# Reordering the hand-written step lists of all four engines in the front part of a hybrid RWKV / gated FFN / Mamba block

## The chip, the cores and the metric

The kernel runs on one core of a Trainium2 chip. The metric is device time in microseconds (us) of one execution. The core has five engines that run their own instruction streams and meet only at semaphores: TensorE (PE in the rows; PEld is its weight load), VectorE (DVE), ScalarE (ACT), GpSimd (POOL) and SyncE (SP, which here only issues transfers).

## The reference

Four sequences of 512 positions with 128 channels, all float32. The block is three parts with residuals:

```python
x = x + attn_a(layernorm(x))          # RWKV time mix, then channel mix
x = x + ffn(layernorm(x))             # down(silu(gate) * up), int weights / 127
x = attn_b(x)                         # x + mamba(layernorm(x))
x = x + ffn(layernorm(x))             # the same FFN again

# attn_a: h = ln(x); k, v, sr = products of mixes of h and h shifted by one
#   wkv: running maximum p and sums aa, bb over time, out = (e1*aa + e2*v) / (e1*bb + e2)
#   x += (sr * wkv) @ att_ow;  h = ln(x)
#   x += sigmoid(h_mix @ f_rw) * (square(relu(h_mix @ f_kw)) @ f_vw)
# mamba: xi, z = split(xn @ in_proj); xc = silu(conv4(xi)); dt, B, C = projections of xc
#   h[t] = exp(dt*A) * h[t-1] + (dt*xc) * B[t];  y = sum over 16 states of h*C
#   out = ((y + xc*D_skip) * silu(z)) @ out_proj
```

## The kernel before

The program has two parts. The **front** takes every sequence from the load to the inputs of Mamba's recurrence: first norm, time mix, channel mix, first FFN, Mamba's input projections, convolution, dt, B and C. The **loop** then runs 64 units, 16 states for each of the four sequences (called q, 0 to 3), each a scan on VectorE over 128 x 1024 elements; the later steps of each sequence (output projection, last norm, second FFN) lie between the units.

In the front every step works on one whole sequence, that is on a tile of 128 x 512 or two of them, and is a small Python function, `step(q)`, that issues semaphore waits and then a few instructions. Each engine has an order written out by hand: a tuple of `(step, unit)` pairs that a loop calls one after the other. An engine runs its list strictly in that order, so a step whose inputs are late holds up everything behind it on its engine. The waits count by sequence (`wait_ge(k_out, q + 1)`), and so the four sequences of one step stand in the order 0, 1, 2, 3 in every list.

The steps of which the text below speaks, with their lines in the kernel before:

- TensorE: `turn1` to `turn4` (L303, four transposes of 128 x 128 after each norm), `key_product`, `value_product`, `receptance_product` (L309, with the weights `att` and `other`), `added` (L309 with `minus_eye`, subtracts the running maximum from the keys), `numerator` (L309 with `eye`), `att_output` (L355, L357), `first_keys` and `more_keys` (L363, L364), `first_down` (L316 with `ffn`), `gate0` to `gate2` (L400) and `up0` to `up2` (L405), `inputs` (L415, L416), `gates` (L420, L421), `x_projection` (L426, L427), `dt_late_half` (L431), `dt_first_half` (L436).
- ScalarE: `key_weights`, `value_weights`, `receptance_weights` (L644, L645: they split the three weight matrices), `other_weights` (L659 and L662; its second part waits for the FFN weights' load), `first_h` (L667), `first_norm` (L705), `second_h` (L715), `begin_conv`, `conv_silu` (L784), `take_low` (L789), `take_bc` (L794), `take_stack` (L798), `second_part` (L802), `softplus` (L806).
- VectorE: `normalise1` to `normalise4` (L942), `running_max` (L966), `out_difference` (L971), `finish_wkv` (L1015), `mix_keys` (L1027), `convolve` (L1085, six instructions for a sequence), `first_rest` and `second_rest` (L1092, L1096), `first_drive_input` (L1100).
- GpSimd: `root1` to `root4` (L1269 to L1275, the reciprocal root for each norm), `second_difference` (L1314), `add_streams`, `own_part` and others.

Between front and loop stands one hand-over for all four sequences. VectorE waits `dt_made >= 4` (all four `softplus`), clears two columns (L1175) and starts the loop's first product; TensorE waits for `dt_made` and for `stack3 >= 4` (all four `second_rest`). SyncE's queue stores B and C of all four sequences (after each `take_bc`) before it loads the first row of them for the loop.

Of the kernel before, what the change touches and what calls it, by code (L numbers as in the profile page):

```python
# [74 lines left out]
def build(nc, x_in, vec_in, att_in, fkw_in, frw_in, fvw_in, ffn_in, inp_in, xpj_in, dtw_in, outp_in,  # L75
          ident_in, sel_in, out):
    with ExitStack() as ctx:
# [63 lines left out]
        def hidden_tile(i, q, j):  # L141

            if i == 1 and q == B - 1:
# [43 lines left out]
        stats_turn, var_turn = itertools.count(1), itertools.count(1)  # L187
# [10 lines left out]
        v_weighed, b_summed, a_summed, num_own, num_kept, den_kept, den_made, den_ln, den_inv, num_made, num_scaled = (  # L198
            sem(n) for n in ("v_weighed", "b_summed", "a_summed", "num_own", "num_kept", "den_kept", "den_made",
                             "den_ln", "den_inv", "num_made", "num_scaled"))  # L200
        wkv_made, att_out = sem("wkv_made"), sem("att_out")
        x_att, x_plus, rec_out, rec_tanh, val_out, chan = (
            sem(n) for n in ("x_att", "x_plus", "rec_out", "rec_tanh", "val_out", "chan"))
# [6 lines left out]
        xn_made, xi_out, conv_begun, z_out, z_silu, conv, conv_done, xc_made = (  # L210
            sem(n) for n in ("xn_made", "xi_out", "conv_begun", "z_out", "z_silu", "conv", "conv_done", "xc_made"))
# [83 lines left out]
        def _(pe):  # L295
# [174 lines left out]
            for step, unit in (  # L470
                    (turn1, 0), (turn1, 1), (key_product, 0), (value_product, 0), (key_product, 1), (added, 0),
                    (value_product, 1), (added, 1), (turn1, 2), (turn1, 3), (receptance_product, 0),
                    (value_product, 2), (key_product, 2), (numerator, 0), (value_product, 3), (key_product, 3),
                    (receptance_product, 1), (att_output, 0), (added, 2), (numerator, 1), (added, 3), (turn2, 0),
                    (att_output, 1), (receptance_product, 2), (first_keys, 0), (numerator, 2), (more_keys, 0),
                    (turn2, 1), (receptance_product, 3), (channel_receptance, 0), (channel_values, 0),
                    (first_keys, 1), (numerator, 3), (att_output, 2), (more_keys, 1), (turn3, 0), (att_output, 3),
                    (gate0, 0), (channel_receptance, 1), (up0, 0), (turn2, 2), (gate1, 0), (channel_values, 1),
                    (gate2, 0), (up1, 0), (first_keys, 2), (up2, 0), (turn2, 3), (more_keys, 2), (first_down, 0),
                    (channel_values, 2), (first_keys, 3), (channel_receptance, 2), (turn4, 0), (turn3, 1),  # L480
                    (more_keys, 3), (inputs, 0), (gate0, 1), (channel_receptance, 3), (up0, 1), (turn3, 2),
                    (gates, 0), (gate0, 2), (gate1, 1), (up0, 2), (channel_values, 3), (x_projection, 0), (gate1, 2),
                    (up1, 1), (dt_late_half, 0), (up1, 2), (dt_first_half, 0), (turn3, 3), (gate2, 1), (up2, 1),
                    (gate2, 2), (up2, 2), (gate0, 3), (up0, 3), (first_down, 1), (gate1, 3), (first_down, 2),
                    (gate2, 3), (up1, 3), (up2, 3), (turn4, 1), (first_down, 3), (turn4, 2), (inputs, 1), (inputs, 2),
                    (gates, 1), (turn4, 3), (gates, 2), (inputs, 3), (x_projection, 1), (gates, 3), (dt_late_half, 1),
                    (x_projection, 2), (dt_late_half, 2), (dt_first_half, 1), (x_projection, 3), (dt_first_half, 2),
                    (dt_late_half, 3), (dt_first_half, 3)):
                step(unit)
# [134 lines left out]
        def _(act):  # L624
# [183 lines left out]
            for step, unit in (  # L808
                    (minus_weights, 0), (key_weights, 0), (other_weights, 0), (value_weights, 0), (first_h, 0),
                    (receptance_weights, 0), (first_norm, 0), (first_h, 1), (first_norm, 1), (copy_values, 0),  # L810
                    (first_norm, 2), (exp_kept, 0), (exp_under, 0), (exp_added, 0), (copy_values, 1), (exp_added, 1),
                    (exp_over, 0), (exp_under, 1), (exp_over, 1), (first_h, 2), (exp_kept, 1), (receptance, 0),
                    (first_h, 3), (ln_denominator, 0), (copy_values, 2), (invert, 0), (first_norm, 3),
                    (copy_values, 3), (ln_denominator, 1), (exp_kept, 2), (receptance, 1), (take_attention, 0),
                    (exp_added, 2), (exp_under, 2), (invert, 1), (exp_under, 3), (exp_over, 2), (exp_added, 3),
                    (exp_over, 3), (exp_kept, 3), (second_h, 0), (take_attention, 1), (receptance, 2),
                    (first_positive, 0), (first_squares, 0), (second_positive, 0), (second_h, 1), (second_squares, 0),
                    (receptance, 3), (channel_tanh, 0), (ln_denominator, 2), (invert, 2), (ln_denominator, 3),
                    (first_positive, 1), (invert, 3), (take_attention, 2), (first_squares, 1), (third_norm, 0),
                    (second_positive, 1), (second_squares, 1), (silu0, 0), (take_attention, 3), (second_h, 2),  # L820
                    (silu1, 0), (channel_tanh, 1), (silu2, 0), (first_positive, 2), (first_squares, 2), (second_h, 3),
                    (second_positive, 2), (second_squares, 2), (first_positive, 3), (channel_tanh, 2),
                    (fourth_norm, 0), (third_norm, 1), (first_squares, 3), (skip_weights, 3), (second_positive, 3),
                    (begin_conv, 0), (channel_tanh, 3), (silu0, 1), (third_norm, 2), (second_squares, 3),
                    (keep_gate, 0), (silu1, 1), (silu0, 2), (conv_silu, 0), (take_stack, 0), (take_low, 0),
                    (silu1, 2), (take_bc, 0), (second_part, 0), (softplus, 0), (third_norm, 3), (silu2, 1),
                    (silu2, 2), (silu0, 3), (silu1, 3), (silu2, 3), (fourth_norm, 1), (fourth_norm, 2),
                    (begin_conv, 1), (begin_conv, 2), (keep_gate, 1), (fourth_norm, 3), (keep_gate, 2),
                    (conv_silu, 1), (begin_conv, 3), (take_low, 1), (take_stack, 1), (conv_silu, 2), (keep_gate, 3),
                    (take_bc, 1), (take_bc, 2), (take_low, 2), (conv_silu, 3), (second_part, 1), (take_stack, 2),  # L830
                    (softplus, 1), (take_low, 3), (second_part, 2), (take_bc, 3), (take_stack, 3), (softplus, 2),
                    (second_part, 3), (softplus, 3)):
                step(unit)
# [76 lines left out]
        def _(dve):  # L910
# [8 lines left out]

            def stats_of(k, src, q):

                for n in range(NB):
# [520 lines left out]
```

## Time and profile before

| | us |
|---|---|
| median of 3 runs (405.4 to 405.6) | 405.44 |
| profiled execution: its own time | 406.12 |
| its span, first to last instruction | 404.3 |
| from the span's start to the clearing of the two columns (L1175) | 168.59 |
| from there to the end of the span (the loop and the last steps) | 235.71 |

Busy time in the whole span: TensorE 333.3 us (82%), VectorE 339.5 (84%), GpSimd 253.3 (63%), ScalarE 229.5 (57%). Between the span and the execution's time lie 1.8 us. The busy shares are averages over the front and the loop, whose limits differ; the stages are read apart below.

### The profile page before, as it was taken

Reading aid. Unit: us, or ns where it says so; the run is one execution under the profiler, and the core shown is the slowest. Engines: PE = TensorE matmul, PEld = TensorE weight load, DVE = VectorE, ACT = ScalarE, POOL = GpSimd, SP = SyncE. Lnnn points to the kernel's source line nnn. Section 1 sums busy time; section 2 is a strip of 40 time slices with the busy share of each in tenths; the row PEclk is TensorE's granted clock in tenths of the full one; section 3 lists DMA queues with packets and bytes.
Section 4 is the critical chain, followed back from the end, with each engine's and each line's share of the span. In section 5 each row is a group of like instructions: output and inputs, shape, how many; then the busy total and the mean of one; then the engine's idle time right before and its main releaser. Section 6 shows DMA issues by size and latency. Waiting matters only on the chain.

```text
span 404.3 us, 3888 instructions
## 1 busy us (share of the span) xinstructions
PE 333.3 (82%) x1156; PEld 170.9 (42%) x1156; DVE 339.5 (84%) x514; ACT 229.5 (57%) x353; POOL 253.3 (63%) x185
## 2 busy tenths in 40 slices
PE   0799699999999888668657786678878888699987
PEld 0345457867647532123222342233424434335366
DVE  6699976585674686399999999989999999999673
ACT  2799559755762398845353453558535476445521
POOL 4553751632012300269999997999989999899610
PEclk9999899999999999559999998999999999999999
DMA  8200000000000000413333332233333153323001
GB/s 261 100 1 0 0 2 1 2 1 2 0 8 1 0 0 14 163 61 103 96 104 105 116 116 81 78 101 99 114 104 92 69 152 106 116 54 113 1 2 53
DMA packets 17575, 26.18 MB, mean 65 GB/s; under 512 B 1801, under 2 KB 6418, under 8 KB 17554
## 3 DMA queue, kind: packets, MB, share of 16 engines
q1 hardware_dynamic: 16210, 24.79, 20.0%
q10 hardware_dynamic: 1344, 1.14, 0.9%
q8 instruction: 9, 0.15, 0.2%
q14 instruction: 12, 0.10, 0.1%
HBM read 24.61 MB, written 1.31 MB: 64 GB/s over the span
## 4 chain that ended last, share of the span: by engine, by line
PE 35%; DVE 27%; issue 13%; ACT 11%; POOL 10%; DMA 2%; ACTq 0%; POOLq 0%; DVEq 0%
DVE SCR L1154 14%; DVE SCR L1142 7%; PE PS L309 7%; PE PS L316 7%; ACT PS L854 4%; POOL SCR L1350 4%; POOL XI L1350 2%; DMA ffn_int<-in_ffn_dram 2%; PE PS L405 2%; PE PS L530 2%; POOL SCR L1365 2%; PE PS L400 2%; PE PS L363 1%; PE PS L364 1%; PE PS L436 1%
## 5 line engine op out<-in xcount | busy, mean ns | idle before, releaser
L1154 DVE TENSOR_TENSOR_SCAN SCR<-PS,SCR 128x1024 f32<-128x1024 f32 x64 | 144.9, 2280 | 1.2 <-POOL SCR L1365 1.2
L854 ACT ACTIVATE PS<-DT,nega 128x511 f32<-128x511 f32 x128 | 83.1, 681 | 92.7 <-DVE SCR L1154 92.4
L1350 POOL TENSOR_TENSOR SCR<-SCR,PP 128x1024 f32<-128x1024 f32 x43 | 101.4, 2368 | 11.1 <-DVE SCR L1154 11.1
L530 PE MATMUL PS<-SCR,eye 128*128 128x512 f32 x176 | 85.1, 608 | 7.9 <-POOL SCR L1350 7.8
L1142 DVE TENSOR_TENSOR SCR<-DU,PS 128x1024 f32<-128x1024 f32 x48 | 57.5, 1199 | 1.3 <-PE PS L517 1.3
L1365 POOL TENSOR_TENSOR SCR<-DU,XI 128x512 f32<-128x512 f32 x32 | 41.0, 1281 | 25.6 <-DMA XI<-bc_rows 25.6
L530 PEld LDWEIGHTS PS<-SCR,eye 128*128 128x128 f32 x176 | 33.2, 194 | 41.3 <-issue 26.2
L1350 POOL TENSOR_TENSOR XI<-SCR,PP 128x1024 f32<-128x1024 f32 x20 | 47.5, 2383 | 2.5 <-DVE SCR L1154 2.5
L517 PE MATMUL PS<-H,sel 128*128 128x512 bf16 x48 | 19.8, 413 | 32.0 <-DVE SCR L1142 30.5
L1269 POOL TENSOR_SCALAR rstd<-moments 128x4 f32<-128x4 f32 x19 | 4.3, 224 | 58.4 <-DVE moments L930 57.5
L530 PE MATMUL PS<-XI,eye 128*128 128x512 f32 x80 | 39.6, 619 | 1.2 <-POOL XI L1350 1.2
L517 PEld LDWEIGHTS PS<-H,sel 128*128 128x128 bf16 x48 | 4.7, 97 | 61.7 <-DVE SCR L1142 58.1
L1275 POOL TENSOR_TENSOR rstd<-rstd,power 128x4 f32<-128x4 f32 (+1 forms) x19 | 24.7, 1299 | 1.6
L530 PEld LDWEIGHTS PS<-XI,eye 128*128 128x128 f32 x80 | 15.8, 201 | 15.4 <-issue 11.8
L303 PE MATMUL PS<-eye,SCR 128*128 128x128 f32 x64 | 10.4, 295 | 13.8 <-DVE SCR L942 13.8
L316 PEld LDWEIGHTS PS<-ffn,SCR 128*128 128x128 f32 x168 | 19.6, 192 | 3.3 <-issue 1.4
L316 PE MATMUL PS<-ffn,SCR 128*128 128x128 f32 x168 | 20.2, 277 | 0.2 <-DVE SCR L1056 0.2
L1085 DVE SCALAR_TENSOR_TENSOR XC<-XI,vec,XC 128x512 f32<-128x512 f32 x24 | 16.8, 749 | 1.0 <-ACT XC L774 0.7
L303 PEld LDWEIGHTS PS<-eye,SCR 128*128 128x128 f32 x64 | 8.0, 150 | 20.3 <-issue 13.5
L942 DVE TENSOR_SCALAR SCR<-X,moments,rstd 128x128 f32<-128x128 f32 x48 | 14.1, 358 | 2.5 <-POOL rstd L1275 2.5
L926 DVE BATCH_NORM_STATS2 stats<-X 128x6 f32<-128x128 f32 x60 | 13.0, 280 | 3.2 <-DMA X<-in_x_dram 2.8
L309 PE MATMUL PS<-H,att 128*128 128x512 f32 x24 | 14.2, 676 | 1.5 <-ACT H L667 0.8
(169 smaller groups left out, 585.0 us busy)
## 6 DMA issues: line engine op xcount, KB each, us to landing
PP<-bc_rows SPq DMA_DIRECT2D x64, 256.0 KB, 3.2
XI<-bc_rows SPq DMA_DIRECT2D x16, 256.0 KB, 3.3
out_dram<-X SPq DMA_DIRECT2D x3, 256.0 KB, 3.7
ffn_int<-in_ffn_dram ACTq DMA_DIRECT2D x1, 576.0 KB, 8.5
X<-in_x_dram SPq DMA_DIRECT2D x2, 256.0 KB, 3.7
X<-in_x_dram ACTq DMA_DIRECT2D x2, 256.0 KB, 6.0
sel<-in_sel_dram SPq DMA_DIRECT2D x1, 512.0 KB
att<-in_att_dram SPq DMA_DIRECT2D x1, 256.0 KB, 6.6
```

Of the source, the lines that this page charges most:

```text
L303: last = nc.tensor.transpose(blocks(first_bank[k == 5][q])[:, n, :], blocks(src)[:, n, :], ident)
L309: last = mm(dst, w, src, start=(start and j == 0), stop=(j == len(terms) - 1), skip_group_check=True)
L316: last = mm(blocks(dst)[:, n, :], blocks(src)[:, n, :], w, start=(j == 0), stop=(j == len(srcs) - 1), skip_group_check=True)
L517: mm(bank_b, sel[:, s, :], ST[g], start=True, stop=True).then_inc(b_spread, 1)
L530: last = mm(bank_y[:, h, :], ident, term_ring[n % TERMS][:, h, :], start=False, stop=(n % NS == NS - 1), skip_group_check=True)
L854: last = activation(decay_ring[n % 2][:, h, 1:T], DT[g][:, h, 1:T], ACT.Exp, scale=nega[:, NS * h + s:NS * h + s + 1])
L1085: last = ve.scalar_tensor_tensor(out=XC[q][:, h, :], in0=XI[q][:, h, tap:tap + T], scalar=v(CONVW + TAPS * h + tap), in1=XC[q][:, h, :], o ...
L1142: ve.tensor_tensor(drive_ring[r], DU[n // NS][:], bank_b.unsqueeze(1).to_broadcast([P, DH, T]), ALU.mult).then_inc(driven, 1)
L1154: ve.tensor_tensor_scan(flat(state_ring[r]), flat(decay_ring[r % 2]), flat(drive_ring[r]), 0.0, ALU.mult, ALU.add).then_inc(scanned, 1)
L1275: gp.tensor_tensor(rstd[q][:, 0:m, :], rstd[q][:, 0:m, :], power[:, 0:m, :], ALU.pow).then_inc(rstd_made[k], 1)
L1350: gp.tensor_tensor(term_ring[n % TERMS], state_ring[r], c_ring[r].unsqueeze(1).to_broadcast([P, DH, T]), ALU.mult).then_inc(weighed, 1)
L1365: made = gp.tensor_tensor(drive_ring[APART][:, h, :], DU[g][:, h, :], b_ring[i % 2], ALU.mult)
```

## The change

The four tuples of `(step, unit)` pairs, those of TensorE, ScalarE, VectorE and GpSimd, are replaced by permutations of themselves. The steps are the same and so are their instructions; the loop's code is the same. Four semaphores with which VectorE waited for its own earlier instruction (`den_kept`, `num_scaled`, `chan`, `conv`) become one, `vector_part`, whose counts are noted down as the list is walked, since with one counter for several kinds of step the number to wait for depends on the order.

```diff
+            parts = {}
+            def part_made(last, key):
+                last.then_inc(vector_part, 1)
+                parts[key] = next(part_turn)
...
             def denominator(q):
-                dve.wait_ge(den_kept, q + 1)
+                dve.wait_ge(vector_part, parts["den_kept", q])
...
             for step, unit in (
-                    (turn1, 0), (turn1, 1), (key_product, 0), (value_product, 0), (key_product, 1), (added, 0),
+                    (turn1, 0), (key_product, 0), (turn1, 1), (turn1, 2), (key_product, 1), (added, 0),
...
-                    (minus_weights, 0), (key_weights, 0), (other_weights, 0), (value_weights, 0), (first_h, 0),
+                    (minus_weights, 0), (key_weights, 0), (value_weights, 0), (first_h, 0), (other_weights, 0),
```

The first place is ScalarE at the start of the program. `H0` is written by `first_h` 0, which TensorE's first product reads; the row `ffn<-ffn_int` is the second part of `other_weights`. Before:

```order
L644 ACTIVATE other<-att,rest_mix 128x128
L645 ACTIVATE att<-att,vec 128x128
L659 ACTIVATE att<-att 128x128
L662 ACTIVATE ffn<-ffn_int 128x384 x3
L644 ACTIVATE other<-att,rest_mix 128x128
L645 ACTIVATE att<-att,vec 128x128
L667 ACTIVATE H0<-PS0,vec 128x512
```

and with the change (all lines are one further down):

```order
L645 ACTIVATE other<-att,rest_mix 128x128
L646 ACTIVATE att<-att,vec 128x128
L645 ACTIVATE other<-att,rest_mix 128x128
L646 ACTIVATE att<-att,vec 128x128
L668 ACTIVATE H0<-PS0,vec 128x512
L660 ACTIVATE att<-att 128x128
L663 ACTIVATE ffn<-ffn_int 128x384 x3
L668 ACTIVATE H1<-PS1,vec 128x512
```

`first_h` 0 has moved from behind `other_weights` to ahead of it.

The second place is TensorE in the time mix, at `turn2` 0 (the row `PS0<-eye,SCR`), which waits for VectorE's `normalise2` 0. Before, `added` 2, `numerator` 1 and `added` 3 stand ahead of it, and `att_output` 1 (`PS1<-U1,eye` and `PS1<-att,SCR`, four times each) behind it:

```order
L309 MATMUL PS2<-PP2,minus_eye 128x512
L309 MATMUL PS1<-SCR,eye 128x512 x2
L309 MATMUL PS3<-PP3,minus_eye 128x512
L303 MATMUL PS0<-eye,SCR 128x128 x4
L355 MATMUL PS1<-U1,eye 128x128
L357 MATMUL PS1<-att,SCR 128x128
```

With the change `numerator` 1, `receptance_product` 3 and `numerator` 2 stand ahead of it:

```order
L310 MATMUL PS1<-SCR,eye 128x512 x2
L310 MATMUL PS3<-H3,att 128x512
L310 MATMUL PS3<-H3,other 128x512
L310 MATMUL PS2<-SCR,eye 128x512 x2
L304 MATMUL PS0<-eye,SCR 128x128 x4
L356 MATMUL PS1<-U1,eye 128x128
L358 MATMUL PS1<-att,SCR 128x128
```

`receptance_product` 2 and 3 and `numerator` 2, which stood behind `turn2` 0, now stand ahead of it. Behind `att_output` 1 came `receptance_product` 2 and then `first_keys` 0; now `first_keys` 0 follows at once.

The third place is ScalarE at the end of the front, from `conv_silu` 3 (`XC3<-XC3`) on. `DT` is written by `softplus`, `H<-PS` by `take_stack`, `U3<-PS3 8x512` by `take_low` 3, `U3<-PS3 32x512` by `take_bc` 3. Before:

```order
L784 ACTIVATE XC3<-XC3 128x1024
L802 ACTIVATE H1<-SCR 64x512
L798 ACTIVATE H2<-PS2 128x512
L806 ACT_TABLE_LOAD
L806 ACTIVATE DT1<-PS1 128x1024
L789 ACTIVATE U3<-PS3 8x512
L802 ACTIVATE H2<-SCR 64x512
L794 ACTIVATE U3<-PS3 32x512
L798 ACTIVATE H3<-PS3 128x512
L806 ACTIVATE DT2<-PS2 128x1024
L802 ACTIVATE H3<-SCR 64x512
L806 ACTIVATE DT3<-PS3 128x1024
```

With the change:

```order
L785 ACTIVATE XC3<-XC3 128x1024
L807 ACT_TABLE_LOAD
L807 ACTIVATE DT0<-PS0 128x1024
L795 ACTIVATE U3<-PS3 32x512
L807 ACTIVATE DT1<-PS1 128x1024
L799 ACTIVATE H3<-PS3 128x512
L790 ACTIVATE U3<-PS3 8x512
L803 ACTIVATE H2<-SCR 64x512
L807 ACTIVATE DT2<-PS2 128x1024
L803 ACTIVATE H3<-SCR 64x512
L807 ACTIVATE DT3<-PS3 128x1024
```

`softplus` 0 stood in the middle of the front with two table loads around it and is now here, `take_bc` 3 has moved ahead of `softplus` 1, and `take_low` 3 behind it. On TensorE `dt_late_half` 0 and `dt_first_half` 0, which stood ahead of `first_down` 3, now stand behind it; `turn1` 1 now stands behind `key_product` 0. On VectorE `first_rest` 1 now stands between `convolve` 2 and `convolve` 3.

## Rows read from the trace of the kernel before

**Rows 1.** Stages: us; busy PE, PEld, DVE, ACT, POOL; PEclk; DMA share; GB/s.

```profile
57.50:133.00 75.50, 74.58 (x391) 50.03 (x389) 49.12 (x146) 48.41 (x64) 19.21 (x27) 1.00 0.01 2
160.40:168.60 8.20, 7.05 (x9) 1.91 (x8) 2.20 (x6) 6.58 (x9) 0.59 (x1) 0.52 0.34 102
```

**Rows 2.** Timeline of TensorE: start, length, operation, count, idle before and its releaser.

```profile
13.65 2.04 PE L309 MATMUL PS<-H,att 128*128 128x512 f32 x2 [0.84 <-ACT H L667]
...
25.86 1.10 PE L309 MATMUL PS<-H,att 128*128 128x512 f32 x2 [0.70 <-DVE XI L985]
...
46.51 0.66 PE L303 MATMUL PS<-eye,SCR 128*128 128x128 f32 x4 [3.18 <-DVE SCR L942]
...
49.91 1.79 PE L309 MATMUL PS<-H,att 128*128 128x512 f32 x2
...
52.39 1.02 PE L363 MATMUL PS<-SCR,fkw 128*128 128x512 f32 x2
53.25 1.02 PE L364 MATMUL PS<-SCR,fkw 128*128 128x512 f32 x2
...
133.14 1.13 PE L405 MATMUL PS<-SCR,ffn 128*128 128x512 f32 x2 [0.96 <-DVE SCR L1056]
...
135.12 2.94 PE L316 MATMUL PS<-ffn,SCR 128*128 128x128 f32 x24 [0.15 <-DVE SCR L1056]
```

**Rows 3.** Timelines of TensorE and ScalarE at the start.

```profile
9.36 1.08 PE L303 MATMUL PS<-eye,SCR 128*128 128x128 f32 x4 [9.36 <-DVE SCR L942]
...
10.90 1.35 ACT L662 ACTIVATE ffn<-ffn_int 128x384 f32<-128x384 int32 x3 [1.02 <-DMA ffn_int<-in_ffn_dram]
...
12.74 0.76 ACT L667 ACTIVATE H<-PS,vec 128x512 f32<-128x512 f32 x1
```

**Rows 4.** Timeline of TensorE, a dt step and a turn.

```profile
115.28 1.12 PE L431 MATMUL PS<-U,dtw 9*128 9x512 f32 x2
116.33 1.12 PE L405 MATMUL PS<-SCR,ffn 128*128 128x512 f32 x2
...
137.90 0.60 PE L303 MATMUL PS<-eye,SCR 128*128 128x128 f32 x4
```

**Rows 5.** Timelines behind turn2 0 (ScalarE, GpSimd, VectorE), and TensorE at an att_output.

```profile
47.20 0.78 ACT L715 ACTIVATE H<-PS,vec 128x512 f32<-128x512 f32 x1 [2.10 <-PE PS L303]
...
48.29 1.02 POOL L1314 TENSOR_TENSOR SCR<-H 128x512 f32<-128x512 f32 x1
...
49.81 0.72 DVE L1027 SCALAR_TENSOR_TENSOR SCR<-SCR,vec,H 128x512 f32<-128x512 f32 x1
...
67.61 0.38 PE L355 MATMUL PS<-U,eye 128*128 128x128 f32 x2
...
69.39 1.02 PE L363 MATMUL PS<-SCR,fkw 128*128 128x512 f32 x2
```

**Rows 6.** Timelines of VectorE, ScalarE and TensorE at the end of the front.

```profile
143.58 12.76 DVE L1085 SCALAR_TENSOR_TENSOR XC<-XI,vec,XC 128x512 f32<-128x512 f32 x18
...
157.38 1.04 ACT L784 ACTIVATE XC<-XC 128x1024 f32<-128x1024 f32 x1
...
157.53 1.12 PE L431 MATMUL PS<-U,dtw 9*128 9x512 f32 x2 [1.29 <-ACT U L789]
...
160.40 1.64 PE L427 MATMUL PS<-XC,xpj 128*128 128x512 f32 x2
...
162.07 0.59 ACT L789 ACTIVATE U<-PS 8x512 f32<-8x512 f32 x1
...
168.59 0.07 DVE L1175 MEMSET PS<- 128x2 f32 x2 [1.75 <-ACT DT L806]
```

**Rows 7.** Timeline of VectorE: a norm beside GpSimd work, and one beside none.

```profile
44.24 2.21 DVE L942 TENSOR_SCALAR SCR<-U,moments,rstd 128x128 f32<-128x128 f32 x4
...
55.08 1.12 DVE L942 TENSOR_SCALAR SCR<-U,moments,rstd 128x128 f32<-128x128 f32 x4 [1.24 <-POOL rstd L1275]
```

**Rows 8.** Timeline of GpSimd: the loop's first product.

```profile
168.01 2.49 POOL L1365 TENSOR_TENSOR SCR<-DU,XI 128x512 f32<-128x512 f32 x2 [25.64 <-DMA XI<-bc_rows]
```

More of the change, by code:

```diff
@@ L476, in _ @@
[L476 to L485, printed above, removed]
@@ L486, in _ @@
-                    (gates, 1), (turn4, 3), (gates, 2), (inputs, 3), (x_projection, 1), (gates, 3), (dt_late_half, 1),
-                    (x_projection, 2), (dt_late_half, 2), (dt_first_half, 1), (x_projection, 3), (dt_first_half, 2),
-                    (dt_late_half, 3), (dt_first_half, 3)):
+                    (turn1, 0), (key_product, 0), (turn1, 1), (turn1, 2), (key_product, 1), (added, 0),
+                    (value_product, 0), (key_product, 2), (added, 1), (turn1, 3), (value_product, 1), (added, 2),
@@ new lines, in _ @@
+                    (receptance_product, 0), (value_product, 2), (key_product, 3), (value_product, 3), (numerator, 0),
+                    (receptance_product, 1), (added, 3), (receptance_product, 2), (att_output, 0), (numerator, 1),
+                    (receptance_product, 3), (numerator, 2), (turn2, 0), (att_output, 1), (first_keys, 0),
+                    (att_output, 2), (more_keys, 0), (numerator, 3), (turn2, 1), (channel_receptance, 0),
+                    (channel_values, 0), (turn2, 2), (first_keys, 1), (att_output, 3), (more_keys, 1),
@@ L489, in _ @@
+                    (dt_first_half, 1), (dt_first_half, 2), (dt_late_half, 3), (dt_first_half, 3)):
                 step(unit)
@@ L814, in _ @@
[L814 to L818, printed above, removed]
@@ L824, in _ @@
[L824 to L828, printed above, removed]
@@ L829, in _ @@
-                    (conv_silu, 1), (begin_conv, 3), (take_low, 1), (take_stack, 1), (conv_silu, 2), (keep_gate, 3),
-                    (take_bc, 1), (take_bc, 2), (take_low, 2), (conv_silu, 3), (second_part, 1), (take_stack, 2),
-                    (softplus, 1), (take_low, 3), (second_part, 2), (take_bc, 3), (take_stack, 3), (softplus, 2),
+                    (minus_weights, 0), (key_weights, 0), (value_weights, 0), (first_h, 0), (other_weights, 0),
+                    (first_h, 1), (first_norm, 0), (first_h, 2), (exp_kept, 0), (exp_added, 0), (exp_kept, 1),
@@ new lines, in _ @@
+                    (silu2, 2), (silu0, 3), (silu1, 3), (keep_gate, 0), (conv_silu, 0), (fourth_norm, 1), (silu2, 3),
+                    (take_low, 0), (take_stack, 0), (second_part, 0), (fourth_norm, 2), (take_bc, 0), (begin_conv, 1),
+                    (begin_conv, 2), (keep_gate, 1), (fourth_norm, 3), (keep_gate, 2), (conv_silu, 1),
+                    (begin_conv, 3), (take_stack, 1), (take_bc, 1), (conv_silu, 2), (take_low, 1), (keep_gate, 3),
+                    (second_part, 1), (take_stack, 2), (take_bc, 2), (take_low, 2), (conv_silu, 3), (softplus, 0),
@@ L832, in _ @@
+                    (take_bc, 3), (softplus, 1), (take_stack, 3), (take_low, 3), (second_part, 2), (softplus, 2),
                     (second_part, 3), (softplus, 3)):
```

134 lines of the change are left out of this document (76 added, 58 removed).

## The prediction

> **What bounds the kernel now.** I read the busy time by stage first. In the long middle of the front, 57.5 to 133 us, TensorE is busy for 74.58 of 75.50 us, while VectorE has 49.12 and ScalarE 48.41 [rows 1]. There a new order can give nothing, unless it moves work out of the stage: TensorE is the limit. So I went to TensorE's timeline and looked only for what is not work: idle time that another engine ended, and rows that took longer than their like. The loop's list is the same in both kernels, and it starts when VectorE clears two columns at 168.59 [rows 6]; the profiled execution ends 235.71 us after that. The question is by how much this one moment moves.
>
> The reader should see three kinds of loss in TensorE's rows [rows 2]. First, its first product starts only at 13.65. Second, it waits: 0.70 us before 25.86, 3.18 before 46.51, 0.96 before 133.14, 0.15 before 135.12. Third, after the long wait its work is slow: a pair that takes 1.02 us at 52.39 took 1.79 at 49.91. From 46.51 to 52.39 lie 5.88 us. The work in there is a turn (0.44, estimated from the 0.60 us row in [rows 4], whose end overlaps the next row by 0.16 as between 52.39 and 53.25), an `att_output` (1.78, from 67.61 to 69.39 [rows 5]) and a product (two pairs, each 0.86 after the other by 52.39 and 53.25 [rows 2], so 1.72), together 3.94. So 1.94 us were lost to the lower clock there. The losses inside the stretch from the first product to the end of `first_down` 3 (135.12 + 2.94 = 138.06) are 0.70 + 3.18 + 1.94 + 0.96 + 0.15 = 6.93 us.
>
> **The change part by part.** I cut the front at two points, the start of TensorE's first product and the end of `first_down` 3, and ask for each piece how long it is in the new order.
>
> *The start.* ScalarE stood idle for 1.02 us until the FFN weights' load let `other_weights` go on at 10.90, and only behind that and `value_weights` came `first_h` 0, at 12.74 [rows 3]. Its input, `turn1` 0, had ended at 9.36 + 1.08 = 10.44. In the new order only `value_weights` stands between, and it fits into the idle time. `first_h` then runs from about 10.5 for 0.76 us, and with the 0.15 us that passed between its end (13.50) and the product (13.65) TensorE starts at 11.40: 2.25 us earlier. `other_weights` is hidden behind that product; its first reader is an `att_output`, some 25 us later.
>
> *Work moved.* `dt_late_half` 0 and `dt_first_half` 0 leave the stretch before `first_down` 3: two times 1.05 us (115.28 to 116.33 [rows 4]). `turn1` 1 comes into it: at most 0.60. Net 1.50 less. The two dt steps are not gone; they fall into the last piece, where TensorE waits anyway.
>
> *The waits.* The 3.18 us before `turn2` 0, and with it the slow rows, should go: at that place TensorE now has `receptance_product` 2 and 3 and `numerator` 2 to do first, three steps of 1.72 us, 5.16 in all, more than the hole. The 0.70 goes in the same way, since `receptance_product` 0 no longer stands next to the scan that it waits for. The 1.11 before `first_down` 3 go because steps of other sequences stand between each `up` and the `gate` that reads behind it. But the new order makes waits of its own.
> - `key_product` 1 follows `turn1` 1 with only `turn1` 2 (0.44) between. `first_h` 1 takes 0.76, and the hand-overs and the tail of the turn some 0.3, so about 0.6 is waited.
> - `added` 0 and `added` 2 come close behind the `out_difference` that they read, in a stretch where VectorE is full. The rows do not show this; the bounds are nothing and the 0.70 that TensorE waited for VectorE in the same stretch. I take half of it for each, 0.7 together.
> - `first_keys` 0 hangs on a chain behind `turn2` 0: `second_h` 0.78, `second_difference` 1.02, `mix_keys` 0.72, with 0.45 for hand-overs (0.31 of it seen between 47.98 and 48.29), 2.97 in all [rows 5]. Before, an `att_output` and a product covered it; now only the `att_output` of 1.78. About 1.2 us are waited there or just ahead of it.
>
> That is 2.5 us of new waits for 6.93 of old losses: 4.43 less. Of what stands ahead in the other lists, ScalarE's has four table loads fewer, and from 57.5 us on ScalarE, VectorE and GpSimd have slack [rows 1], so I cost their moves there at nothing; the cover is TensorE's work, and if that had a hole a late step would show at its full length.
>
> *The tail.* Before, `first_down` 3 to the clearing is 168.59 - 138.06 = 30.53 us. In the new order I add up the chain. From `first_down` 3 to the first convolution the steps are the same: 143.58 - 138.06 = 5.52. The convolutions take 12.76 for 18 instructions, and `first_rest` 1, priced as one of these, 0.71, now stands among them. `conv_silu` 3 is 1.04 and I give 0.2 for its hand-overs [rows 6]. Then TensorE's `x_projection` 3, a product, 1.88 to its end. Now `softplus` 1 stands ahead of `take_low` 3, and it needs `dt_first_half` 1, which stands behind the projection: 1.05, then 1.04 for `softplus` 1 (priced as `conv_silu`, the same size). Two copies of 0.59, `take_stack` and `take_low` 3. Then `dt_late_half` 3 and `dt_first_half` 3, 2.10, and `softplus` 3, 1.04. With some 0.2 of hand-overs the sum is 28.7: 1.8 less. This is all at the higher clock. Before, TensorE had fallen to the lower level by 160.4: the stage has a granted clock of 0.52, that is 1.2 GHz, and a pair took 1.64 instead of 1.02 [rows 1, 6]. If the whole chain from `x_projection` 3 ran at that level, its 1.88 and three dt steps would cost 5.0 more, and the tail would be 3.2 longer than before. I take the first value: before, the rows fell to that pace only behind a wait of 1.29 [rows 6], and in the new order the first wait as long comes behind `x_projection` 3, so that little is left to be slowed.
>
> The sum: 2.25 + 1.50 + 4.43 + 1.80 = 9.98 us. The profiled execution has 406.12, of which 404.3 are span, and is 0.7 above the median; I take the difference off the median: 405.44 - 9.98 = 395.5.
>
> **What speaks against it.** A norm that took 1.12 us at 55.08 took 2.21 at 44.24, while GpSimd worked [rows 7], and that one held up `turn2` 0. A new order pairs other instructions, and each such meeting on the path costs 1.1. The Trainium skill, SBUF — State Buffer, in its section "SBUF: two separate sides", says that VectorE and GpSimd share a port pair as an exclusive lock and that the loser is blocked for a whole instruction. By that rule every norm that meets a GpSimd step loses about that step's length, and the row agrees; three such norms on the path would make the sum 3.3 smaller.
>
> **The rivals.**
> 1. *The tail runs at the lower clock, or norms meet GpSimd.* Half to all of the 5.0 us of the tail comes back, or two to four meetings of 1.1. The time would be 397.5 to 400.5. For it: the tail before did fall [rows 1]. Against: ahead of `first_down` 3 TensorE has less idle time than before.
> 2. *The order fits better than I allow.* The 2.5 us of new waits do not arise: 393.0; and the first product, whose first pair took 2.04 us instead of 1.02 [rows 2], also runs sooner at full pace, another 1 to 1.9: 391.5.
> 3. *Slower: TensorE stays at the lower level in the time mix.* The new start has waits in its first microseconds (at `key_product` 1 and `added` 0), where TensorE, once at its first product, had none until 25.1. If these keep it at the pace of its first row until `turn2` 0, its work from there (46.51 - 3.18 - 13.65 = 29.7 us, less the wait of 0.70 and a first product of nearly 4) is 25 us and takes 25 more: 420.5. It decides against the change once 10 us of work are slowed. Against it: after the 0.70 us wait the row at 25.86 took 1.10, the full pace [rows 2]. The Trainium skill, TensorE: Matmul & The Clock Gate, in its part "The HAM clock gate", says that the low clock is the default and that only sustained activity releases it; by that rule a start in pieces would be slow for longer, and the time would be between 395.5 and this rival's.
> 4. *No change: the loop is not started by the front's end, or gives the time back.* GpSimd's first product of the loop came at 168.01, released by the load of B [rows 8], 0.6 us before the clearing; that load waits for `take_bc` 3. If it stayed late, the start would stay: 405.4. Against it: `take_bc` 3 now stands ahead of `softplus` 1 and so moves with the front, even by more.
>
> **How the numbers follow.** Forecast, 393.0 to 397.5: 0.58. Rival 1, 397.5 to 400.5: 0.20. Rival 2, below 393.0: 0.11. Between 400.5 and 404.6, more of rival 1 or some of rival 3: 0.04. Rival 4, within 0.2% (0.8 us, about what a measurement of this kernel can tell from no change): 0.02. Slower, rival 3: 0.05. That makes faster 0.93, same 0.02, slower 0.05. The range goes from rival 2's lower end, 391.5, to rival 1's upper end, 400.5.
>
> **What would show it.** In the profile of the changed kernel: TensorE's first product (L310) at about 11.4; no wait over 1 us between 12 and 120 us, the largest around `first_keys` 0 (near 50 us); `first_down` 3 ending near 129.9 (138.06 - 2.25 - 1.50 - 4.43); the clearing near 158.6, with TensorE's pairs in the last dt steps at 1.0 and not 1.9 us; and the loop as long as before, 235.7. The prediction is wrong if TensorE has a new wait of several microseconds in the time mix, if its granted clock is near 0.5 in a stretch where it was 1.00, or if the loop grows by more than a microsecond.

## The result, and the profile after

The changed order takes 401.31 us (median of 6 executions, 399.22 to 403.06), the order before 405.65 (6 executions on the same chip, 405.4 to 406.42). The ratio is 0.9888 (95% interval 0.9864 to 0.9912): 4.3 us faster, less than half of the 9.98 forecast and 0.8 above the range. The profiled execution of the change took 399.59 with a span of 397.8.

TensorE's timeline of the changed kernel, from the first norm to the end of the front (start, length, operation, count, idle before and its releaser):

```profile
10.07 1.09 PE L304 MATMUL PS<-eye,SCR 128*128 128x128 f32 x4 [10.07 <-DVE SCR L950]
12.18 2.05 PE L310 MATMUL PS<-H,att 128*128 128x512 f32 x2 [1.02 <-ACT H L668]
...
17.04 1.10 PE L310 MATMUL PS<-H,att 128*128 128x512 f32 x2 [0.58 <-ACT H L668]
...
19.69 1.10 PE L310 MATMUL PS<-PP,minus_eye 128*128 128x512 f32 x2 [0.69 <-DVE SCR L979]
...
48.09 0.66 PE L304 MATMUL PS<-eye,SCR 128*128 128x128 f32 x4 [0.19 <-DVE SCR L950]
49.52 0.46 PE L356 MATMUL PS<-U,eye 128*128 128x128 f32 x2 [0.78 <-issue]
...
59.80 0.66 PE L304 MATMUL PS<-eye,SCR 128*128 128x128 f32 x4 [1.06 <-DVE SCR L950]
...
77.06 0.65 PE L304 MATMUL PS<-eye,SCR 128*128 128x128 f32 x4 [0.39 <-DVE SCR L950]
...
128.63 2.84 PE L317 MATMUL PS<-ffn,SCR 128*128 128x128 f32 x24
...
151.54 1.12 PE L432 MATMUL PS<-U,dtw 9*128 9x512 f32 x2 [0.91 <-ACT U L790]
...
156.94 1.12 PE L437 MATMUL PS<-U,dtw 9*128 9x512 f32 x2 [1.22 <-DVE SCR L1105]
157.90 1.35 PE L432 MATMUL PS<-U,dtw 9*128 9x512 f32 x2
159.05 1.91 PE L437 MATMUL PS<-U,dtw 9*128 9x512 f32 x2
```

Against [rows 2]: the 3.18 us ahead of `turn2` 0 are 0.19 (48.09), the rows behind it run at 1.0 again, and no wait is left ahead of `first_down` 3 (128.63) in this stretch of the timeline. But the waits between the first product and that step are 0.58, 0.69, 0.19, 0.78, 1.06 and 0.39, together 3.69 (the view names no releaser for the 0.78; `att_output` 1 stands there, and `finish_wkv` 1, whose result it reads, ran on VectorE at 48.73 for 0.69), and the last dt steps still end at 1.91 a pair, the pace of [rows 6].

VectorE, ScalarE and GpSimd of the same execution, at the start, at the end of the front and at one place between (133 us) that the account below needs:

```profile
4.28 0.87 DVE L934 BATCH_NORM_STATS2 stats<-X 128x6 f32<-128x128 f32 x4 [3.08 <-DMA X<-in_x_dram]
...
6.08 0.87 DVE L934 BATCH_NORM_STATS2 stats<-X 128x6 f32<-128x128 f32 x4 [0.51 <-DMA X<-in_x_dram]
...
11.25 0.78 ACT L668 ACTIVATE H<-PS,vec 128x512 f32<-128x512 f32 x1 [0.51 <-PE PS L304]
...
133.55 0.69 DVE L1109 TENSOR_TENSOR H<-SCR,H 32x512 bf16<-32x512 f32 x1
...
133.61 0.69 POOL L1282 TENSOR_SCALAR rstd<-moments 128x4 f32<-128x4 f32 x1 [4.39 <-DVE moments L938]
...
162.09 0.07 DVE L1188 MEMSET PS<- 128x2 f32 x2 [1.30 <-ACT DT L807]
```

`first_h` 0 runs at 11.25 in place of 12.74, right behind the turn. The reader can cut this execution at the prediction's marks. The table does it for every kernel below, from its own profiled execution, each column read from the rows of L310 (L309), L317 (L316) and the clearing; the second column is that one execution's time, not the median. "Middle" is first product to end of `first_down` 3, "tail" from there to the clearing.

| kernel | time | first product | `first_down` 3 ends | clearing | middle | tail |
|---|---|---|---|---|---|---|
| before | 406.12 | 13.65 | 138.06 | 168.59 | 124.41 | 30.53 |
| forecast | | 11.40 | 129.9 | 158.6 | 118.48 | 28.7 |
| after | 399.59 | 12.18 | 131.47 | 162.09 | 119.29 | 30.62 |
| after, again | 402.30 | 12.15 | 131.82 | 164.84 | 119.67 | 33.02 |
| before, new start | 404.32 | 12.43 | 136.07 | 166.85 | 123.64 | 30.78 |
| after, old start | 400.90 | 13.47 | 132.72 | 163.42 | 119.25 | 30.70 |
| after, new tail | 401.14 | 11.52 | 131.17 | 163.64 | 119.65 | 32.47 |
| after, two fillers | 398.43 | 11.57 | 131.23 | 160.96 | 119.66 | 29.73 |
| new tail, two fillers | 398.43 | 11.77 | 131.43 | 160.94 | 119.66 | 29.51 |
| after, GpSimd moved | 403.50 | 11.66 | 131.29 | 166.00 | 119.63 | 34.71 |
| all three together | 399.37 | 11.29 | 131.09 | 161.89 | 119.80 | 30.80 |
| before, filler | 405.49 | 13.17 | 137.57 | 168.00 | 124.40 | 30.43 |
| after, first filler | 399.06 | 11.63 | 131.18 | 161.59 | 119.55 | 30.41 |
| after, second filler | 401.37 | 11.41 | 131.06 | 163.87 | 119.65 | 32.81 |
| all three, GpSimd later | 397.00 | 11.45 | 129.99 | 159.49 | 118.54 | 29.50 |

From the clearing to the end of the span it is 397.8 - 162.09 = 235.71 us, as before to the hundredth: the loop neither gave nor took. The miss is in the front, and its pieces sum up: of the profiled executions' 6.5 us (404.3 - 397.8) the start gave 1.47 (forecast 2.25), the middle 5.12 (5.93), the tail -0.09 (1.80). The other 2.2 us up to the medians' 4.3 lie between executions: 0.47 before (406.12 - 405.65), 1.72 after (401.31 - 399.59). The execution profiled again (402.30) lies nearer the median: there the start gave 1.50, the middle 4.74, and the tail is 2.49 longer than before.

### The profile page after: what moved, and what is told of

It is laid out like the page before. It is cut to its first block, busy times and chain, and to the rows that moved or that the text cites. A ratio compares the mean times of both kernels' runs of the same rounds, so it can differ in the third digit from the quotient of the medians.

```text
span 397.8 us, 3876 instructions
## 1 busy us (share of the span) xinstructions
PE 325.6 (82%) x1148; PEld 168.6 (42%) x1156; DVE 341.2 (86%) x514; ACT 224.6 (56%) x349; POOL 254.6 (64%) x185
## 4 chain that ended last, share of the span: by engine, by line
PE 31%; DVE 31%; issue 13%; POOL 12%; ACT 9%; DMA 1%; POOLq 0%; DVEq 0%; another core or an unknown queue 0%; SPq 0%; ACTq 0%
DVE SCR L1167 15%; DVE SCR L1155 7%; PE PS L317 7%; PE PS L310 6%; ACT PS L855 4%; POOL SCR L1363 4%; DVE SCR L950 3%; PE PS L406 3%; PE PS L401 2%; POOL XI L1363 2%; PE PS L531 2%; POOL SCR L1378 2%; POOL rstd L1288 2%; DVE stats L934 2%; PE PS L304 1%
## 5 line engine op out<-in xcount | busy, mean ns | idle before, releaser
L518 PE MATMUL PS<-H,sel 128*128 128x512 bf16 x40 | 16.3, 408 | 33.0 <-DVE SCR L1155 32.8
L1282 POOL TENSOR_SCALAR rstd<-moments 128x4 f32<-128x4 f32 x19 | 6.4, 336 | 52.8 <-DVE moments L938 52.1
L317 PEld LDWEIGHTS PS<-ffn,SCR 128*128 128x128 f32 x168 | 19.7, 192 | 3.4 <-issue 1.6
L317 PE MATMUL PS<-ffn,SCR 128*128 128x128 f32 x168 | 20.1, 276 | 0.0
L950 DVE TENSOR_SCALAR SCR<-X,moments,rstd 128x128 f32<-128x128 f32 x48 | 16.1, 407 | 1.7 <-POOL rstd L1288 1.7
L756 ACT ACTIVATE SCR<-PS 128x512 f32<-128x512 f32 x12 | 6.9, 594 | 17.2 <-PE PS L401 17.2
```

Of the source, the lines that this page charges most:

```text
L317: last = mm(blocks(dst)[:, n, :], blocks(src)[:, n, :], w, start=(j == 0), stop=(j == len(srcs) - 1), skip_group_check=True)
L518: mm(bank_b, sel[:, s, :], ST[g], start=True, stop=True).then_inc(b_spread, 1)
L950: last = ve.tensor_scalar(blocks(tile(q, 0))[:, n, :], blocks(src[q])[:, n, :], moments[q][:, n, 0:1], rstd[q][:, m, n:n + 1], ALU.subtrac ...
```

## Experiments

**What makes executions of the change differ.** The six executions order themselves by TensorE's mean granted clock: 0.974 at 399.2 and 399.6, 0.966 and 0.965 at 401.1 and 401.5, 0.962 and 0.957 at 402.7 and 403.1. The same kernel was profiled again.

> The changed kernel once more, unchanged, to see where its executions differ (399.2 to 403.1 us so far, the longer ones at a lower mean granted clock of TensorE, 0.957 against 0.974). Theory A, the clock in the time mix: in the longer executions TensorE runs a further stretch of some 7 to 14 us at 1.2 GHz, near its waits at 12 to 20 us or 47 to 60 us, so a profile of a longer execution shows a granted clock near 0.5 there, and the time falls as the clock rises. Theory B, the tail: the stretch is at the end of the front, near 155 to 170 us, and only its length differs. Theory C, the loads: the clock is by the way, and the start of TensorE's first product (12.18 us in the profile so far) differs by microseconds. Median 401 under each.

Measured: 401.6 (401.31 to 402.3), ratio 0.9889 (0.9865 to 0.9912); here and below a ratio is to the order before on the same chip, whose median was 405.44 to 405.88. These six agree within 1.0 us, and the mean granted clock no longer orders them (0.970 at 401.82, 0.962 at 401.41). The profile has 402.3. TensorE's timeline of this second execution, in the tail:

```profile
151.89 1.12 PE L432 MATMUL PS<-U,dtw 9*128 9x512 f32 x2 [0.92 <-ACT U L790]
153.06 1.11 PE L427 MATMUL PS<-XC,xpj 128*128 128x512 f32 x2
153.99 1.88 PE L428 MATMUL PS<-XC,xpj 128*128 128x512 f32 x2
155.81 3.77 PE L437 MATMUL PS<-U,dtw 9*128 9x512 f32 x4
159.93 2.07 PE L432 MATMUL PS<-U,dtw 9*128 9x512 f32 x2 [0.35 <-ACT U L790]
```

The granted clock by stretch, of the tail and its end in the first execution, and of the end in the second (us; busy PE, PEld, DVE, ACT, POOL; PEclk; DMA share; GB/s):

```profile
131.47:162.09 30.62, 26.81 (x61) 9.47 (x59) 21.74 (x41) 27.78 (x36) 4.14 (x5) 0.94 0.20 52
157.90:162.00 4.10, 3.06 (x5) 0.72 (x4) 2.07 (x4) 3.12 (x4) 1.08 (x1) 0.57 1.01 278
```

```profile
155.00:163.00 8.00, 7.65 (x10) 2.27 (x8) 4.60 (x6) 5.09 (x8) 0.00 (x0) 0.50 0.60 164
```

The order, the first wait (0.92) and the rows up to 153.06 are the same. Then TensorE falls to 0.50 of full speed, 1.2 GHz, at `x_projection` 3, four microseconds earlier than in the first execution. That makes the tail 2.40 us longer (33.02 against 30.62); the rest of the 2.7 us is 0.35 in the first products (two rows of 1.9 us where the other had 1.56 and 1.04). So between these two executions the moment at which TensorE falls makes the difference, not a load or the loop; the other ten were not profiled.

**The start alone, in either order.** `other_weights` put behind `first_h` 0 in the order before, and ahead of it in the changed order:

```diff
 before
-                    (minus_weights, 0), (key_weights, 0), (other_weights, 0), (value_weights, 0), (first_h, 0),
+                    (minus_weights, 0), (key_weights, 0), (value_weights, 0), (first_h, 0), (other_weights, 0),
 after
-                    (minus_weights, 0), (key_weights, 0), (value_weights, 0), (first_h, 0), (other_weights, 0),
+                    (minus_weights, 0), (key_weights, 0), (other_weights, 0), (value_weights, 0), (first_h, 0),
```

> The kernel before with one step moved: other_weights behind first_h 0 on ScalarE. By my sum the start alone gives 2.25 us (403.4). Rival: what follows the first product is bound by VectorE's chain of running_max and scans up to TensorE's long wait at turn2 0, and half or less of it arrives (404.5), or the wait before turn2 0 grows by the same amount and nothing does (405.6).

> The changed kernel with other_weights put back ahead of value_weights on ScalarE, as before, so that the first product waits for the FFN weights' load again. By my sum it is 2.25 us longer than the changed kernel (403.5). Under theory C its executions agree as closely as those of the kernel before (within 1 us), since that load sets the start; under theory A they still differ by 3 us or more.

Measured: before with the new start 404.91, ratio to before 0.9984 (0.9967 to 1.0002); after with the old start 403.65, 0.9942 (0.992 to 0.9963), that is 2.05 above the changed kernel on the same chip. TensorE's timeline of each, the former first:

```profile
9.28 1.09 PE L303 MATMUL PS<-eye,SCR 128*128 128x128 f32 x4 [9.28 <-DVE SCR L942]
11.53 1.11 PE L303 MATMUL PS<-eye,SCR 128*128 128x128 f32 x4 [1.16 <-DVE SCR L942]
12.43 1.91 PE L309 MATMUL PS<-H,att 128*128 128x512 f32 x2
```

```profile
9.38 1.08 PE L304 MATMUL PS<-eye,SCR 128*128 128x128 f32 x4 [9.38 <-DVE SCR L950]
13.47 2.04 PE L310 MATMUL PS<-H,att 128*128 128x512 f32 x2 [3.00 <-ACT H L668]
```

From `turn1` 0 to the first product it is 4.09 us with the old place of `other_weights` and 2.11 in the changed kernel (10.07 to 12.18). In the order before, `turn1` 1 still stands between and the distance is 3.15. The start's 2 us are real in the changed order. In the order before, the front's end came 1.74 earlier in the one profile, the median by 1.0 (405.88 to 404.91), and the interval includes no change; what took the rest there stays open. The old start also left the spread (400.9 to 405.34), so the new start and its earlier first product are not what spreads the executions. My theory C took from six executions that the order before agrees within 1 us; in 23 on this chip it took 404.56 to 408.00, so a spread of this size is not new with the change.

**The tail reordered.** `take_low` 3, which the last two products wait for, moved ahead of `take_bc` 3 and `softplus` 1, and VectorE's `first_drive_input` 0 behind two `rest` steps:

```diff
-                    (take_bc, 3), (softplus, 1), (take_stack, 3), (take_low, 3), (second_part, 2), (softplus, 2),
+                    (take_low, 3), (take_stack, 3), (take_bc, 3), (softplus, 1), (second_part, 2), (softplus, 2),
...
-                    (convolve, 2), (first_rest, 1), (convolve, 3), (first_drive_input, 0), (first_rest, 2),
-                    (first_rest, 3), (second_rest, 1), (second_rest, 2), (second_rest, 3)):
+                    (convolve, 2), (first_rest, 1), (convolve, 3), (first_rest, 2), (second_rest, 1),
+                    (first_drive_input, 0), (first_rest, 3), (second_rest, 2), (second_rest, 3)):
```

> The changed kernel with another tail: on ScalarE take_low 3 and take_stack 3 stand ahead of take_bc 3 and softplus 1, on VectorE first_rest 2 and second_rest 1 stand ahead of first_drive_input 0. In the changed kernel dt_first_half 2 waited 1.22 us for first_rest 2, which stood behind first_drive_input 0. Expected: that wait goes, the two columns are cleared 1.3 us earlier after conv_silu 3 (before: 9.5 us from the end of conv_silu 3), and the median falls by about 1.3 to 399.9. Rival: the lower clock of the last dt steps takes it back, and nothing changes.

Measured: 401.65, ratio 0.9879 (0.9848 to 0.991): nothing gained. In its profile TensorE fell at 152.41 and had no wait behind it: its pairs at 1.9 us alone set the end. At like clock the new lists are worth little too: with the fillers of the next experiment the tail is 29.51 with them and 29.73 without. In the changed kernel two chains end almost together: `take_low` 3 ends at 157.72, and `dt_first_half` 2, which the prediction's sum leaves out and which waits for `first_rest` 2, holds TensorE until 157.90.

**Products that only keep TensorE busy.** A pair of products, whose results nothing reads, ahead of `dt_late_half` 2 (the wait of 0.91) and of `dt_first_half` 2 (1.22):

```diff
+            def filler():
+                pe.wait_ge(z_silu, B)
+                mm(PB[B - 1], ident, XC[0][:, 0, :], start=True, stop=True)
             def dt_late_half(q):
+                if q == 2:
+                    filler()
...
             def dt_first_half(q):
+                if q == 2:
+                    filler()
```

> The changed kernel with two pairs of matmuls added on TensorE whose results nothing reads, one ahead of dt_late_half 2 and one ahead of dt_first_half 2, where TensorE waited 0.91 and 1.22 us. Theory, the clock in the tail: TensorE's fall to 1.2 GHz comes of its waits in the tail and slows the last steps by up to 2.7 us in most executions; with the waits filled the pairs of the last dt steps stay at 1.0 to 1.1 us, the columns are cleared near 161 us in every execution, and the median falls to 399 to 399.8 with a spread under 1.5 us. Rival, the order alone: the chain of waits sets the tail and the added work lies in it, so that the median is 401.3 to 402.5.

> The other tail (take_low 3 and take_stack 3 ahead of softplus 1, first_rest 2 ahead of first_drive_input 0) with the same two pairs of matmuls. It gave nothing without them (401.65), at the lower clock. Theory: with the clock held its shorter chain shows, and the median is 398.3 to 399.3. Rival: the fall comes all the same, 401 to 402.

Measured: 398.7 (398.17 to 399.2), ratio 0.9824 (0.9804 to 0.9844); with the new tail 398.21 (397.93 to 398.45), 0.9811 (0.9791 to 0.983). TensorE's timeline with the two fillers (L432):

```profile
150.32 1.12 PE L432 MATMUL PS<-XC,eye 128*128 128x512 f32 x2
...
155.41 1.12 PE L432 MATMUL PS<-XC,eye 128*128 128x512 f32 x2
156.70 1.12 PE L445 MATMUL PS<-U,dtw 9*128 9x512 f32 x2 [0.17 <-DVE SCR L1113]
...
158.52 1.02 PE L445 MATMUL PS<-U,dtw 9*128 9x512 f32 x2
```

More work on TensorE makes the kernel 2.6 us faster than the changed order (401.31): the two waits are filled, and in this execution the last pairs run at 1.02 where they had taken 1.35 to 2.07. That the spread got smaller is not shown: it is 1.0 us in these five executions, and without fillers it was 3.8 in the first six and 1.0 in the second.

**Which of the two waits, and the order before.** The same pair ahead of one of the two steps alone, and ahead of `dt_late_half` 2 in the order before, where TensorE had waited 1.29:

> The changed order with only the pair of products ahead of dt_late_half 2 (the wait of 0.91 us); nothing reads their result. The two pairs together gave 398.7. If it is the first of the two waits that brings the fall of the clock, this one gives nearly all of it: 398.5 to 399.5. If it is the second, longer wait (1.22 us), the median stays at 400.5 to 402.

> The changed order with only the pair of products ahead of dt_first_half 2 (the wait of 1.22 us); nothing reads their result. If the first wait brings the fall, it comes ahead of this pair in most executions and the median stays at 400.5 to 402; if the second does, 398.5 to 399.5.

> The order before with one pair of products more on TensorE ahead of dt_late_half 2, where TensorE waited 1.29 us; nothing reads their result. If the order before also pays for the lower clock from there to the clearing of the streams (the 1.64 us at 160.40 in place of about 1.0), the median comes to 402.5 to 403.5, and what the order alone is worth, at a like clock, is the distance to the changed order with its two pairs (398.7): about 4 us, as without them. If the fall is a matter of the changed order alone, the median stays at 405.6.

Measured: first alone 398.82 (398.36 to 399.77), ratio 0.9833; second alone 401.37 (399.63 to 403.66), 0.9894; order before 405.31 (403.52 to 407.74), ratio 0.9994 (0.9973 to 1.0015). TensorE's timelines, of the first, the second, and the order before:

```profile
156.65 1.12 PE L443 MATMUL PS<-U,dtw 9*128 9x512 f32 x2 [1.22 <-DVE SCR L1111]
157.61 1.14 PE L438 MATMUL PS<-U,dtw 9*128 9x512 f32 x2
158.55 1.91 PE L443 MATMUL PS<-U,dtw 9*128 9x512 f32 x2
```

```profile
151.13 1.12 PE L436 MATMUL PS<-U,dtw 9*128 9x512 f32 x2 [0.92 <-ACT U L796]
152.30 1.99 PE L427 MATMUL PS<-XC,xpj 128*128 128x512 f32 x2
...
155.88 1.12 PE L443 MATMUL PS<-U,dtw 9*128 9x512 f32 x2
...
159.06 1.97 PE L436 MATMUL PS<-U,dtw 9*128 9x512 f32 x2
```

```profile
157.03 1.12 PE L437 MATMUL PS<-U,dtw 9*128 9x512 f32 x2 [0.43 <-ACT U L795]
...
159.91 1.55 PE L427 MATMUL PS<-XC,xpj 128*128 128x512 f32 x2
```

In the changed order the first wait decides. With it filled, the fall comes only at the last pair and the median is as with both. With it left, a fall comes in this profile right behind it, at 152.30, ahead of the filler. TensorE is back at the full pace from 155.88 (granted clock 1.00 up to 159.06) and falls a second time at 159.06, though the second wait is filled. A fall is thus not for good: the order before with the new start also fell, at 157.45, and ran a pair in 1.02 again at 161.97. In the order before, the filler cuts the wait ahead of it to 0.43, and TensorE falls at the same place as without it (159.91; 160.40 in [rows 6]). So my expectation for it failed: making the wait just ahead of it 0.86 shorter did not move the fall there.

**GpSimd beside the norms.** The wait of 1.06 at 59.80 is for `normalise2` 1. VectorE's and GpSimd's timelines of the changed kernel there:

```profile
57.21 2.53 DVE L950 TENSOR_SCALAR SCR<-U,moments,rstd 128x128 f32<-128x128 f32 x4 [0.91 <-POOL rstd L1288]
...
57.13 0.52 POOL L1323 MEMSET U<- 9x512 f32 x1
57.62 1.27 POOL L1318 TENSOR_TENSOR X<-X,U 128x512 f32<-128x512 f32 x1
```

These two GpSimd steps, `set_ones` 0 and `add_streams` 1, were moved behind `root3` 0, with and without the fillers and the new tail:

```diff
-                    (own_part, 3), (kept_part, 3), (root2, 1), (set_ones, 0), (add_streams, 1), (root2, 2),
-                    (second_difference, 1), (second_difference, 2), (root3, 0), (root2, 3), (second_difference, 3),
+                    (own_part, 3), (kept_part, 3), (root2, 1), (root2, 2),
+                    (second_difference, 1), (second_difference, 2), (root3, 0), (set_ones, 0), (add_streams, 1), (root2, 3), (second_difference, 3),
```

> The changed kernel with set_ones 0 and add_streams 1 moved behind root3 0 in GpSimd's list. In the changed kernel normalise2 1 took 2.53 us beside them, against 1.1 alone, and TensorE then waited 1.06 us for it at turn2 1. Theory: each such meeting on TensorE's path costs its length; normalise2 1 takes 1.1 us, the wait goes, and first_down 3 ends 1 us or more earlier after the first product (119.3 us in the changed kernel). The median falls by about 1 if the tail does not give it back (400.4). Rival: TensorE waits elsewhere instead, and nothing changes.

> All three together: the other tail, the two added pairs of matmuls and GpSimd's moved steps. If each acts for itself, the median is the one of the other tail with added pairs less 1 us (397.5 to 398.5), and the fastest of all. Rival: the lower clock returns and it is 400 to 401.5.

Measured: 402.18, ratio 0.9906 (0.9878 to 0.9933); with fillers and new tail 398.79, 0.9826 (0.9805 to 0.9846). No gain. In the second of these kernels TensorE fell although both waits are filled; its timeline there:

```profile
156.32 1.12 PE L445 MATMUL PS<-U,dtw 9*128 9x512 f32 x2
157.28 1.76 PE L438 MATMUL PS<-U,dtw 9*128 9x512 f32 x2
158.85 1.91 PE L445 MATMUL PS<-U,dtw 9*128 9x512 f32 x2
```

From 148.00 to 157.28 it had been busy for all of the 9.28 us at a granted clock of 1.00; from there to 160.80 the clock is 0.52. So a fall needs no wait close ahead of it, and the fillers put it off or, in some executions, avoid it.

Timelines of VectorE, GpSimd and TensorE with the steps moved alone:

```profile
56.91 1.11 DVE L950 TENSOR_SCALAR SCR<-U,moments,rstd 128x128 f32<-128x128 f32 x4 [0.91 <-POOL rstd L1288]
...
69.51 2.50 DVE L950 TENSOR_SCALAR SCR<-X,moments,rstd 128x128 f32<-128x128 f32 x4 [1.18 <-POOL rstd L1288]
...
69.42 0.51 POOL L1323 MEMSET U<- 9x512 f32 x1
69.91 1.25 POOL L1318 TENSOR_TENSOR X<-X,U 128x512 f32<-128x512 f32 x1
...
72.07 0.66 PE L304 MATMUL PS<-eye,SCR 128*128 128x128 f32 x4 [1.34 <-DVE SCR L950]
```

The first norm is back at 1.11 and its wait is gone, but the pair now meets `normalise3` 0, which takes 2.50, and TensorE waits 1.34 for that one: the middle stays at 119.63. So the two steps went further back, behind `second_difference` 3:

```diff
-                    (second_difference, 1), (second_difference, 2), (root3, 0), (set_ones, 0), (add_streams, 1), (root2, 3), (second_difference, 3),
+                    (second_difference, 1), (second_difference, 2), (root3, 0), (root2, 3), (second_difference, 3), (set_ones, 0), (add_streams, 1),
```

> The changed order with both pairs of products and the tail's new order (398.21 so far), and set_ones 0 and add_streams 1 of GpSimd behind second_difference 3, where no norm runs beside them. If the 2.53 us of the norm beside these two is what the middle lost against the forecast, both norms take 1.1 us, the stretch from the first product to the end of first_down 3 comes from 119.7 to about 118.3 and the median to about 397.2. Rival: the wait only moves to another step, as it did when they stood behind root3 0, and the median stays at 398.2 to 398.8.

Measured: 397.82 (396.89 to 399.88), ratio 0.9809 (0.978 to 0.9837). VectorE's timeline of this kernel, the two norms:

```profile
56.51 1.11 DVE L958 TENSOR_SCALAR SCR<-U,moments,rstd 128x128 f32<-128x128 f32 x4 [0.91 <-POOL rstd L1296]
...
69.12 1.11 DVE L958 TENSOR_SCALAR SCR<-X,moments,rstd 128x128 f32<-128x128 f32 x4 [1.18 <-POOL rstd L1296]
```

Both norms take 1.11 and the middle is 118.54, 1.1 less: in the profile the meeting is shown as the cause of that 1.1. By the medians (397.82 against 398.21) it can't be told from no gain, since three of six executions had a mean clock of 0.969 or 0.970 and took 398.3 to 399.9, the three at 0.978 took 396.9 to 397.3. It has the lowest median of all kernels run, 7.6 us below before.

## Why the prediction was wrong in size

**The start** was right as a mechanism. The forecast's distance from `turn1` 0 to the first product is 11.40 - 9.36 = 2.04, and 2.11 was measured. What the forecast took as fixed is the start of `turn1` 0: it came 0.71 later in the profiled execution, since the load of the first sequence let VectorE's statistics begin at 4.28 (before: 4.01) and that of the second held them for 0.51 up to 6.08 (before: 5.39, without a wait). In the eight edited kernels that keep this start the first product came at 11.29 to 11.77, nearly the forecast's 11.40.

**Moved work and waits** (1.50 + 4.43) gave 5.12 to 4.74 of 5.93. The old losses went as described, but the new waits are 3.69 where I had 2.5. `key_product` 1 waited 0.58 (forecast 0.6), `added` 0 and 2 0.69 and nothing (0.7 together), `turn2` 0 and `att_output` 1 behind it 0.97 (1.2, put at `first_keys` 0). What I missed are 1.06 and 0.39 at two turns behind norms. The first is the meeting of a norm with GpSimd of [rows 7], which the prediction put into rival 1, not into the sum. The rule of the Trainium skill, SBUF — State Buffer, "SBUF: two separate sides", that of the two engines the one that starts first holds the port pair that they share for its whole instruction and the other is blocked, agrees in kind: 2.53 and 2.50 beside two GpSimd steps, 1.11 beside none. The page ties that to certain kinds of VectorE operations, which no run here separates. The prediction's reading of it, that every norm that meets a GpSimd step loses that step's length, is too wide: in the kernel before a norm took 1.11 at 10.53 although a `root` step of 1.64 us on 128 x 8 elements ran from 10.58. Nor does each slow norm count: the changed order has five (1.93, 2.53, 1.82, 2.06 and 2.05 us) where the order before has two (2.21 and 1.88), and TensorE waited for one of the five. Moving these steps, in the kernel with the fillers and the new tail, brought the middle from 119.66 to 118.54; the forecast was 118.48.

**The tail** is the step that failed: "I take the first value", all at the higher clock. It should have given 1.80 us; it gave -0.09 in the first profiled execution and -2.49 in the one profiled again, where it makes 4.3 of the 6.2 us that are missing from the forecast. Two things were wrong in it. The chain itself is 1.0 longer than my 28.7: with the fillers, all pairs at 1.0, it is 29.73. Of this 0.49 lie ahead of the first convolution (131.47 to 137.48, 6.01 against 5.52): `second_rest` 0 now meets the first instruction of `root4` 3, which takes 0.69 at 133.61 where GpSimd's timeline of the kernel before has 0.19:

```profile
140.20 0.19 POOL L1269 TENSOR_SCALAR rstd<-moments 128x4 f32<-128x4 f32 x1 [5.44 <-DVE moments L930]
```

The rest lies in 0.1 to 0.3 each at the convolutions, `conv_silu` 3, `x_projection` 3 and `softplus` 3 (in the kernel with the fillers it has to wait for `second_part` 3, which ends at 159.84, 0.3 after its product), less 0.24 at the copies. And TensorE does fall. Against those 29.73 that cost 0.9 us in the first profiled execution (30.62), 3.3 in the one profiled again (33.02), and 5.0 with the GpSimd steps moved alone (34.71), which is the forecast's own price for it. My argument against it, that little would be left to slow behind the first wait over a microsecond, was wrong in its premise, that it takes a wait as long as the 1.29 of before: the fall followed a wait of 0.92, in one execution with both waits filled it followed none, and the order before falls at the same place even with its 1.29 cut to 0.43.

**The rivals.** Rival 1 is what happened in kind, with 0.9 to 5.0 us of the tail's 5.0 and one meeting on the path; its sum lacked the 1.0 of the chain and the 0.8 of the start. Rival 2 did not come: the new waits were 3.69, and the first pair still took 2.05. Rival 3 did not come: rows are at the full pace from 17.04 on. Rival 4 did not either: GpSimd's first product of the loop came at 160.92 and the loop kept its 235.71.

What stays open is what makes TensorE fall where it does, and why the same order falls at 154 in one execution and at 158 in another. The runs show this much: counted from the end of `first_down` 3, the first slow row came after 20.1 to 22.2 us in four of the six profiled executions of the changed order and its variants that leave the wait of 0.91 us, and after 26.4 in the other two; in the five with that wait filled it came after 26.2 us at the earliest, and in two of them not at all.

## What to carry to other kernels

When an order is made denser, price its last stretch at both clock levels and by several executions: here the fall of TensorE's clock took back 0.9 to 5.0 us of what the order gained, and a pair of products without a use in the right wait was worth 2.5 us where another order of the tail gave nothing. The right wait was found only by trying. A meeting of VectorE and GpSimd goes where the list sends it; before moving a step, look at which norm stands at its new place and whether the path waits for it. Cut the front at a few marks and compare piece by piece, since a median hides a piece that gave nothing.

## What was not expected of the hardware

TensorE fell to 1.2 GHz in a stretch in which it was busy for 26.81 of 30.62 us and no wait was over 1.22 us. A filler of 1.12 us ahead of one wait of 0.91 took the median from 401.31 to 398.82; the same filler ahead of the next wait, some five microseconds later, gave 401.37. With both waits filled TensorE fell in one execution behind 9.28 us in which it had been busy throughout.
